# A new order of issue for an attention kernel, with 13 dummy products on TensorE in place of 24

**Profile.** One profiled execution on the slowest core, in us unless ns is written; L12 is line 12 of the kernel. 1 busy time (PEld: TensorE's weight loads), 2 busy tenths in 40 slices (PEclk: granted clock), 3 DMA queues, 4 the chain that ended last, 5 costly groups with the idle time before them and its releaser, 6 DMA issues.

```text
span 167.0 us, 3218 instructions; the slowest of 8 cores (165.5 to 167.0 us)
## 1 busy us (share of the span) xinstructions
PE 155.8 (93%) x965; PEld 111.8 (67%) x965; DVE 116.0 (69%) x322; ACT 106.4 (64%) x260; POOL 80.1 (48%) x154
## 2 busy tenths in 40 slices
PE   4999999988999997899999999999999999999970
PEld 3889778855899875386475647565666747588850
DVE  2857898999983796736888789977277571310794
ACT  0863975176632678888999899686989948710000
POOL 6074506999679566544433588222036443030311
PEclk9999999999999999789999999999999999999996
DMA  3889707900008701018068322826080000000033
GB/s 78 250 235 270 238 18 255 59 0 2 4 8 162 90 5 31 2 31 249 2 91 196 80 80 67 181 71 187 8 184 32 4 4 2 0 0 4 0 123 129
DMA packets 8771, 14.32 MB, mean 86 GB/s; under 512 B 1307, under 2 KB 2160, under 8 KB 8754
## 3 DMA queue, kind: packets, MB, share of 16 engines
q1 hardware_dynamic: 8710, 14.11, 35.3%
q10 hardware_dynamic: 44, 0.01, 0.0%
HBM read 12.11 MB, written 1.09 MB: 79 GB/s over the span
## 4 chain that ended last, share of the span: by engine, by line
PE 70%; DVE 16%; issue 6%; POOL 2%; ACT 1%; DMA 1%; DVEq 1%; ACTq 0%; POOLq 0%
PE ps_o L812 10%; PE ps_pt L787 10%; PE ps_g L827 7%; PE ps_s L777 5%; PE ps_s L827 5%; PE ps_s L653 4%; PE ps_s L778 4%; PE ps_s L731 4%; PE ps_g L731 3%; PE ps_o L731 3%; PE ps_g L700 3%; PE ps_pt L797 2%; DVE xt_lo L1452 2%; PE ps_g L756 2%; DVE pts L1423 2%
## 5 line engine op out<-in xcount | busy, mean ns | idle before, releaser
L1546 DVE CUSTOM_DVE_ANT_0 pr<-ps_s,tb,nsn 128x512 f32<-128x512 f32 (+1 forms) x64 | 33.5, 547 | 14.5 <-PE ps_s L778 13.5
L1051 ACT ACTIVATE pr<-pr,mn 128x512 f32<-128x512 f32 (+1 forms) x64 | 35.1, 551 | 0.3
L787 PE MATMUL ps_pt<-ident,pr 128*128 128x128 f32 x160 | 23.2, 278 | 0.1
L787 PEld LDWEIGHTS ps_pt<-ident,pr 128*128 128x128 f32 x160 | 18.4, 142 | 7.1 <-ACT pr L1051 3.1
L812 PE MATMUL ps_o<-pts,v 128*64 128x512 f32 (+3 forms) x128 | 21.6, 448 | 0.2 <-DVE pts L1561 0.2
L777 PE MATMUL ps_s<-ka,qa 128*128 128x512 f16 (+1 forms) x64 | 18.7, 306 | 1.3 <-DVE mn L1546 1.3
L778 PE MATMUL ps_s<-kb,qb 65*128 65x512 f16 (+1 forms) x64 | 18.7, 304 | 0.0
L1188 POOL TENSOR_TENSOR rq<-qssg,half 128x8 f32<-128x8 f32 x8 | 14.1, 1773 | 5.8 <-DVE qssg L1480 5.6
L1064 ACT ACTIVATE pts<-ps_pt 128x512 f32<-128x512 f32 x24 | 13.8, 591 | 4.4 <-PE ps_pt L787 3.9
L1241 POOL TENSOR_TENSOR dn<-nsn,mn 128x4 f32<-128x4 f32 x16 | 3.1, 198 | 21.9 <-DVE mn L1546 21.9
L777 PEld LDWEIGHTS ps_s<-ka,qa 128*128 128x128 f16 x64 | 6.3, 99 | 10.9 <-DVE mn L1546 5.3
(11 more groups left out here) (272 smaller groups left out, 399.8 us busy)
## 6 DMA issues: line engine op xcount, KB each, us to landing
tb<-bias_rows SPq DMA_DIRECT2D x8, 512.0 KB, 5.3
xs<-x SPq DMA_DIRECT2D x8, 256.0 KB, 4.8
qa<-L_cond_Wq SPq DMA_DIRECT2D x4, 512.0 KB, 13.1
xs<-L_cond_Wout SPq DMA_DIRECT2D x4, 512.0 KB, 6.2
pr<-L_cond_w SPq DMA_DIRECT2D x2, 512.0 KB, 7.5
qb<-qa SPq DMA_DIRECT2D x7, 128.0 KB, 2.2
out<-xs SPq DMA_DIRECT2D x3, 256.0 KB, 2.1
wkv_in<-L_cond_Wkv SPq DMA_DIRECT2D x1, 256.0 KB, 14.1
```

The lines of the kernel that those rows point to most:

```text
L787: mm = pe.transpose(ps_pt[n % 2][:, col + (t - b) * P:col + (t - b + 1) * P], pr[:, slot(p, h), S_AT[t] + (t - b) * P:S_AT[t] + (t - b + 1 ...
L1051: act.activation(e, e, ACT.Exp, bias=mn[:, s, t:t + 1], scale=-1.0, accum_out=rs[:, s, t:t + 1]).then_inc(exp_done, 1)
L1546: dve.tensor_tensor_reduce(pr[:, s, S_AT[t]:S_AT[t] + S_N[t]], ps_s[i % SBANKS][:, 0:S_N[t]], tb[p % 2][:, h, 0:S_N[t]], 1.0, nsn[:, t, 2 ...
```

**Old kernel.**

| what | before |
|---|---|
| time, two runs | 168.11 and 185.69 us, median 176.9 us |
| time of the profiled execution | 168.8 us |
| its span (slowest core; all cores) | 167.0 us (165.5 to 167.0) |
| mean granted TensorE clock of the cores | 0.982 to 1.000 |
| TensorE (PE) busy | 155.8 us, 93% of the span, 965 products |
| VectorE (DVE), ScalarE (ACT), GpSimd (POOL) busy | 116.0, 106.4, 80.1 us |
| share of the chain that ended last | PE 70%, DVE 16%, issue 6%, POOL 2% |

**Task.**

```python
def ln(x, g, eps=1e-05):
    mean = x.mean(axis=-1, keepdims=True)
    var = ((x - mean) ** 2).mean(axis=-1, keepdims=True)
    return (x - mean) * jax.lax.rsqrt(var + eps) * g
def rel_pos_bias(n, w0, b0, g0, w1, b1, g1, w2, b2, dtype):
    pos = jnp.arange(-n + 1, n, dtype=dtype)[:, None]
    h = jax.nn.silu(ln(pos @ w0 + b0, g0))
    h = jax.nn.silu(ln(h @ w1 + b1, g1))
    h = h @ w2 + b2
    ...
xn = ln(x, g_norm)
q = (xn @ Wq).reshape(b, n, HEADS, DIM_HEAD).transpose(0, 2, 1, 3)
kv = xn @ Wkv
...
q = l2norm(q) * q_scale
k = l2norm(k) * k_scale
sim = jnp.einsum('bhid,bjd->bhij', q, k) * SCALE + attn_bias   # causal and padding masks
attn = jax.nn.softmax(sim, axis=-1)
out = jnp.einsum('bhij,bjd->bhid', attn, v)
...
return x + ln(out @ Wout, g_out)
```

**Modification.** The list has 762 entries in place of 773. Eleven warm_up entries are gone, all of them from warm_up:13 on; the 13 that are left stand elsewhere. add_b1 comes straight after turn_roots. The lead of every engine is reordered: stats_x and mean_x of x stand before scale_net on VectorE, for instance, and lo_wq:3 goes from GpSimd to VectorE. In the pairs of heads the same entries come in a slightly other order, and ten small copies and subtractions (drain, lo_out) go to another of the engines that can do them. The dummy product writes to another bank. Nothing else is added or left out. The diff, cut to the lead and the bank:

```diff
-    line_net:0 warm_up:0 fill:0 small_constants:0 drain_vectors:0 turn_vectors:0 sign_b1:0 warm_up:1 warm_up:2 root_null_key:0
-    root_net:0 fill:1 fill:2 lo_w1:0@gpsimd mean_net:0 sums_net:0 warm_up:3 warm_up:4 stats_x:0 centre_net:0 moments_by_part:0
-    moments_net:0 warm_up:5 warm_up:6 warm_up:7 turn_vectors:1 rest_net:0 warm_up:8 warm_up:9 warm_up:10 cast_null:0 warm_up:11
-    warm_up:12 warm_up:13 stats_x:1 split_net:0 null_key:0 guard_net:0 scale_null_key:0 split_b1:0 stats_x:2 mean_x:0 scale_net:0
-    mean_x:1 drain_ends:0 scale_net:1 drain_vectors:1 stats_x:3 mean_x:2 scale_net:2 mean_x:3 scale_net:3 drain_cast:0 root_x:0
-    fill_ones:0 lo_hidden:0 turn_roots:0 warm_up:14 warm_up:15 turn_ends:0 warm_up:16 warm_up:17 warm_up:18 warm_up:19 warm_up:20
-    warm_up:21 warm_up:22 warm_up:23 add_b1:0 add_b1:1 add_b1:2 add_b1:3 null_key_weights:0 line_net:1 line_net:2 line_net:3 hi_w1:0
-    hi_hidden:0 hi_hidden:1 hi_hidden:2 hi_w1:1 hi_hidden:3 silu_net:0 hi_wq:0 hi_wq:1 silu_net:1 silu_net:2 hi_wq:2
-    place_null_value:0 hidden_product:0 hidden_product:1 normalise_x:0 normalise_x:1 normalise_x:2 normalise_x:3 lo_w1:1@vector
-    lo_hidden:1 lo_wq:0@vector lo_hidden:2 lo_wq:1@vector lo_wq:2@gpsimd lo_x:0 lo_x:1 lo_x:2 lo_hidden:3 hidden_low:0 hidden_low:1
-    turn_x:0 hidden_low:2 hidden_low:3 turn_x:1 turn_x:2 turn_x:3 hidden_low:4 hidden_low:5 hidden_low:6 hidden_low:7
-    hidden_product:2 hidden_product:3 hidden_low:8 hidden_low:9 hidden_low:10 hidden_low:11 hidden_low:12 hidden_low:13
-    hidden_low:14 hidden_low:15 lo_wq:3@gpsimd null_key_weights:1 null_key_weights:2 null_key_weights:3 root_hidden:0 root_hidden:1
-    root_hidden:2 root_hidden:3 hi_x:0 silu_net:3 hi_wq:3 hi_x:1 hi_x:2 hi_x:3 hi_wo:0 hi_wq:4 project_q:0 project_q:1 lo_x:3
-    null_weights:0 null_weights:1 stats:0 stats:1 mean:0 mean:1 stats:2 stats:3 mean:2 mean:3 null_weights:2 centre:0 centre:1
...
+    sign_b1:0 small_constants:0 root_null_key:0 line_net:0 drain_vectors:0 fill:0 root_net:0 lo_w1:0@gpsimd sums_net:0 centre_net:0
+    moments_by_part:0 stats_x:0 stats_x:1 warm_up:0 warm_up:1 warm_up:2 warm_up:3 turn_vectors:0 warm_up:4 turn_vectors:1 mean_net:0
+    warm_up:5 warm_up:6 moments_net:0 warm_up:7 warm_up:8 warm_up:9 warm_up:10 rest_net:0 turn_ends:0 warm_up:11 warm_up:12
+    cast_null:0 turn_roots:0 split_net:0 null_key:0 mean_x:0 guard_net:0 drain_vectors:1 scale_null_key:0 split_b1:0 stats_x:2
+    mean_x:1 stats_x:3 drain_cast:0 mean_x:2 mean_x:3 scale_net:0 scale_net:1 scale_net:2 root_x:0 drain_ends:0 fill_ones:0
+    scale_net:3 lo_hidden:0 normalise_x:0 add_b1:0 add_b1:1 add_b1:2 add_b1:3 null_key_weights:0 line_net:1 line_net:2 hi_w1:0
+    line_net:3 hi_hidden:0 hi_hidden:1 hi_hidden:2 hi_wq:0 silu_net:0 silu_net:1 hi_hidden:3 silu_net:2 silu_net:3 hi_wq:1 hi_w1:1
+    normalise_x:1 lo_hidden:1 lo_wq:0@vector normalise_x:2 normalise_x:3 lo_wq:1@vector lo_wq:2@gpsimd lo_hidden:2 lo_w1:1@vector
+    lo_hidden:3 lo_x:0 lo_x:1 null_weights:0 hidden_product:0 hidden_product:1 hidden_low:0 hidden_low:1 hidden_low:2 hidden_low:3
+    hidden_low:4 turn_x:0 turn_x:1 turn_x:2 turn_x:3 hidden_low:5 hidden_product:2 hidden_low:6 hidden_low:7 hidden_product:3
+    hidden_low:8 hidden_low:9 hidden_low:10 hidden_low:11 hidden_low:12 hidden_low:13 hidden_low:14 hidden_low:15 null_key_weights:1
+    null_key_weights:2 null_key_weights:3 null_key_weights:4 root_hidden:0 root_hidden:1 root_hidden:2 fill:1 root_hidden:3 hi_x:0
+    hi_x:1 hi_x:2 hi_wq:2 place_null_value:0 place_null_value:1 hi_wq:3 hi_wq:4 hi_wq:5 hi_wo:0 hi_x:3 hi_wq:6 hi_wq:7
+    place_null_value:2 project_q:0 project_q:1 lo_x:2 null_weights:1 lo_wq:3@vector stats:0 stats:1 mean:0 stats:2 mean:1 mean:2
+    lo_x:3 stats:3 null_weights:2 mean:3 centre:0 centre:1 centre:2 centre:3 null_key_weights:5 null_key_weights:6
+    null_key_weights:7 sum_q:0 null_weights:3 null_weights:4 null_weights:5 null_weights:6 sum_q:1 null_weights:7 turn_hidden:0
+    turn_hidden:1 turn_hidden:2 turn_hidden:3 square_q:0 silu:0 silu:1 silu:2 silu:3 square_q:1 table_product:0 scale_q:0
...
@@ -650,7 +648,7 @@
                 if n == 0:
                     pe.wait_ge(net_zero, 1)
                     pe.wait_ge(id_made, 1)
-                pe.matmul(net_banks[0][:, 0:P], avg[:], ident[:], start=True, stop=True)
+                pe.matmul(ps_o[:, 0:P], avg[:], ident[:], start=True, stop=True)
             def hidden_product(k):
```

More of the change, by code:

```diff
@@ L71 @@
-    hidden_low:14 hidden_low:15 lo_wq:3@gpsimd null_key_weights:1 null_key_weights:2 null_key_weights:3 root_hidden:0 root_hidden:1
-    root_hidden:2 root_hidden:3 hi_x:0 silu_net:3 hi_wq:3 hi_x:1 hi_x:2 hi_x:3 hi_wo:0 hi_wq:4 project_q:0 project_q:1 lo_x:3
-    null_weights:0 null_weights:1 stats:0 stats:1 mean:0 mean:1 stats:2 stats:3 mean:2 mean:3 null_weights:2 centre:0 centre:1
-    centre:2 centre:3 null_key_weights:4 null_key_weights:5 null_key_weights:6 null_key_weights:7 null_weights:3 null_weights:4
@@ L75 @@
[L75 to L111, removed]
@@ L112 @@
-    add_bias:46 add_bias:47 denominator:10 lo_out:3@gpsimd spread:10 denominator:11 out:8 scores:44 scores:45 pv:12 pv:13 pv:14
-    scores:46 turn:29 turn:30 scores:47 scores:48 out:9 out:10 scale_out:4 hi_out:3 hi_out:4 null_exponent:11 drain:32@vector
-    drain:33@scalar turn:31 turn:32 scores:49 scores:50 turn:33 turn:34 spread:11 exponent:48 drain:34@scalar exponent:49
-    exponent:50 exponent:51 exponent:52 exponent:53 pv:15 scores:51 scores:52 scores:53 scores:54 pv:16 pv:17 add_bias:48
@@ L116 @@
-    add_bias:49 add_bias:50 add_bias:51 invert:10 add_bias:52 lo_out:4@gpsimd lo_out:5@gpsimd null_distance:12 invert:11 add_bias:53
-    add_bias:54 add_bias:55 scale_out:5 add_bias:56 null_distance:13 denominator:12 null_distance:14 denominator:13 spread:12
-    denominator:14 turn:35 scores:55 scores:56 turn:36 drain:35 drain:36@scalar drain:37@vector add_bias:57 invert:12 hi_out:5
-    exponent:54 exponent:55 out:2 out:3 scores:57 scores:58 turn:37 turn:38 add_bias:58 exponent:56 drain:38@scalar null_exponent:12
@@ L120 @@
-    exponent:57 null_exponent:13 out:4 turn:39 turn:40 scores:59 scores:60 add_bias:59 add_bias:60 invert:13 add_bias:61 add_bias:62
-    drain:39@scalar null_exponent:14 exponent:58 drain:40@vector add_bias:63 exponent:59 drain:41 exponent:60 spread:13 pv:18
-    scores:61 scores:62 scores:63 pv:19 turn:41 turn:42 pv:20 out:5 out:16 turn:43 exponent:61 exponent:62 null_exponent:15
-    exponent:63 drain:42@scalar drain:43@scalar drain:44@scalar hi_out:6 out:11 turn:44 turn:45 null_distance:15 denominator:15
@@ L124 @@
-    spread:14 spread:15 drain:45@scalar drain:46@scalar hi_null:0 drain:47 invert:14 invert:15 scale_out:6 turn_null:0 pv:21 turn:46
-    turn:47 pv:22 pv:23 out:6 out:12 out:17 out:24 out:13 lo_out:6@vector lo_out:7@gpsimd lo_null:0 scale_out:7 stats_out:0
-    mean_out:0 stats_out:1 centre_out:0 mean_out:1 centre_out:1 out:18 out:14 out:19 out:7 out:20 out:25 out_null:0 out:15
-    out_null:1 out:21 out:22 out:26 out:23 out_null:2 stats_out:2 mean_out:2 out:27 out:28 out:29 out:30 out:31 centre_out:2
@@ L128 @@
-    add_residual:0 add_residual:1 add_residual:2 stats_out:3 mean_out:3 centre_out:3 root_out:0 root_out:1 root_out:2 hi_out:7
-    root_out:3 add_residual:3 out_null:3
+    sign_b1:0 small_constants:0 root_null_key:0 line_net:0 drain_vectors:0 fill:0 root_net:0 lo_w1:0@gpsimd sums_net:0 centre_net:0
+    moments_by_part:0 stats_x:0 stats_x:1 warm_up:0 warm_up:1 warm_up:2 warm_up:3 turn_vectors:0 warm_up:4 turn_vectors:1 mean_net:0
+    warm_up:5 warm_up:6 moments_net:0 warm_up:7 warm_up:8 warm_up:9 warm_up:10 rest_net:0 turn_ends:0 warm_up:11 warm_up:12
@@ new lines @@
+    turn_hidden:1 turn_hidden:2 turn_hidden:3 square_q:0 silu:0 silu:1 silu:2 silu:3 square_q:1 table_product:0 scale_q:0
+    place_mask:0 scale_q:1 project_q:2 project_q:3 turn_q:0 keys_values:0 keys_values:1 turn_q:1 lo_wkv:0 sum_q:2 sum_q:3
+    lo_wq:4@vector finish_table:0 root_q:0 root_q:1 scale_q:2 lo_wq:5@vector lo_wq:6@vector take_kv:0 scale_q:3 lo_q:0@gpsimd
+    lo_q:1@gpsimd scale_k:0 lo_wo:0@vector lo_q:2@vector lo_k:0 lo_q:3@vector root_q:2 root_q:3 lo_wq:7@gpsimd hi_q:0 hi_wkv:0
@@ new lines @@
+    square_q:2 hi_q:1 place_null_value:3 square_q:3 hi_q:2 square_k:0 drain_q:0 hi_wo:1 square_k:1 hi_q:3 copy_k:0 square_q:4
+    drain_q:1 project_q:4 project_q:5 turn_k:0 turn_q:2 turn_q:3 square_q:5 drain_k:0 sum_q:4 sum_q:5 lo_wo:1@vector scale_q:4
+    root_k:0 null_scores:0 null_scores:1 root_q:4 root_q:5 null_scores:2 null_scores:3 lo_q:4@gpsimd root_q:6 first_pair:0 scale_q:5
+    project_q:6 drain_q:2 drain_q:3 hi_q:4 drain_v:0 square_q:6 exponent:0 exponent:1 exponent:2 exponent:3 exponent:4
@@ new lines @@
+    null_distance:0 null_distance:1 flip_v:0 scores:0 scores:1 scores:2 scores:3 scores:4 null_values:0 scores:5 null_scores:4
```

(44 more changed lines are left out.)

**Forecast.** VectorE was taken to limit the lead, and a full TensorE the rest: 1.9 us plus 1.3 us less 0.7 us made 2.5 us, 168.1 - 2.5 = 165.6 us, stated as 165.8 us; 163.8 to 168.2 us in 8 cases of 10.

**After the run.** The changed kernel took 168.18 us (median of 43 runs) beside 168.88 us for the kernel before (median of 42). So the change gains 0.4%, some 0.6 us, and not the forecast 1.4%. The profiled execution took 167.53 us, with a span of 165.7 us.

A forecast was written before the change was run, and what follows sets the result against it.

The forecast's parts named there:

- The step that failed: Lead, TensorE: only one small product, taken as 0.3 us, between root and transposes, so they begin near 10.6 us, 1.9 us earlier.
- The root was ready at 10.34 us, and dummies held it back until 12.51 us.: Lead, TensorE: roots ready at 10.34 us, but their transposes began at 12.51 us, after six records of dummies.
- TensorE's hidden products start 4 us earlier, and that is not kept.: Hidden layer: products can start some 4 us earlier, not kept, as VectorE is the limit before the hidden layer's transposes.
- 1.3 us for statistics moved into VectorE's wait, less 0.7 us for one low part moved to it.: Lead, VectorE: statistics of x in its earlier wait gain about 1.3 us; a low part from GpSimd gives back 0.7 us.
- What the lead gains reaches the end.: Behind the lead: TensorE is full, 19.80 of 20 us, so nearly all of the 2.5 us reaches the end.
- the reordering of the pairs: Pairs of heads, behind the lead: their new order was counted as zero.
- the forecast's sum: Lead: VectorE's gains less the part moved to it, so that the lead ends 2.5 us earlier.
- The clock, the way to the other side.: First 32 hidden products: lower TensorE clock adds 7.4 us, less 4 us: 171.5 us; slower by over 2% given 0.06.

**Why the prediction was wrong.**

**The main cause.** The changed kernel puts turn_ends, a product of two columns, ahead of the transposes of the root. These are the four products on which VectorE's scaling, and so the hidden layer, hangs. turn_ends waits for a transfer of 0.5 KB, vec<-cond. TensorE ran its products in the order of the list, so the transposes waited for that landing too: TensorE stood idle 1.52, 1.81 and 2.07 us on the three slowest cores. With turn_ends moved behind b1's products and all else kept, the kernel took 0.9874 of the time before, where the change took 0.9962. With turn_ends moved ahead in the old order alone, it took 1.0125. So this wait took some 1.5 us (0.9962 - 0.9874 of 168.9 us) of about 2.1 us that the rest of the change brings (0.0126 of 168.9 us).

The Trainium skill says it of TensorE's queue on the page "PSUM — Partial Sum Buffer", section "Engine vs sequencer instructions": matmuls start and complete in program order. The traces agree: on core 3 the root was ready at 10.79 us and its transposes came third behind turn_ends, at 12.80 us.

**What the net gain was made of.** Of these 2.1 us only some 1.4 us is the lead's, the first 38 us up to the transposes of the hidden layer. In 21 of 29 runs of the kernel before, the slowest core had a mean granted clock of 0.981 or 0.982, and these runs took 168.9 us; in the profile such a core was 1.4 us longer than its like, with the clock at 0.93 and 0.90 from 60 to 80 us. The eight runs without such a slowest core took 168.0 us, the changed kernel 168.0 us (none of 40 with such a slowest core), and with turn_ends behind b1's products 166.7 us (none of 6). So the lead gained 1.4 us without the wait and about nothing with it, and the measured 0.6 us is as large as what the dip of the clock had cost. That the new order removed the dip is read from these runs and wasn't isolated. In the three kernels with the old order, with 24 dummies and with 13, the slowest core had such a clock in 30 of 44 runs. In the four kernels with the new order, with 13, 17 and no dummies, it had it in none of 60. Which part of the new order does it stays open.

**The step that failed.** The prediction said that in the new order only one small product stands between the root and its transposes, priced 0.3 us, so that they begin near 10.6 us, 1.9 us earlier. That was wrong in two ways: turn_ends was priced at its work and not at its wait, and it isn't the only one. In the list stand turn_ends, two dummies, the cast of the null key and then the transposes. In place of 0.3 us, it took 2.1 us from the start of turn_ends to the transposes on seven cores (10.68 to 12.80 us on core 3) and 1.2 us on core 5. turn_ends itself began between 8.80 and 10.94 us, after a wait of up to 2.07 us. The transposes began at 10.91 to 13.05 us, against 12.34 to 13.27 us before. The mean over the cores is 0.6 us earlier. Of the three slowest cores two gained 0.5 and 0.4 us, and the third lost 0.5 us. I read the diff for what it takes out of TensorE's list and not for what each entry that is left waits for. The old trace could not show this wait, since the landing was long past at 14.23 us, where turn_ends stood.

**The root was ready at 10.34 us, and dummies held it back until 12.51 us.** Right, but worth less than it looked. Leaving out the eleven dummies in the old order gave 0.9957, 0.7 us. In the new order the root was ready at 10.79 us, 0.45 to 0.6 us later on six of the cores. TensorE's first dummies and a second transpose now stand ahead of the mean of the net; with all dummies gone and turn_ends behind, the transposes began at 10.45 us on most cores.

**TensorE's hidden products start 4 us earlier, and that is not kept.** Right that it is not kept. The first hidden product came 1.4 us earlier on core 1 and 4.7 us earlier on core 5, and the hidden transposes, the products that end the lead, 0.02 and 2.0 us.

**1.3 us for statistics moved into VectorE's wait, less 0.7 us for one low part moved to it.** Too much once the root is early. From the root's transposes to the hidden ones it took 25.8 us before (mean of the cores) and 25.5 us with turn_ends behind: 0.3 us and not 0.6. In the changed kernel it took 25.2 us, 0.6 us less than before, but there the other engines had the wait of TensorE in which to get ahead. The low part that moved took VectorE 1.17 us on core 3 and 1.78 us on core 6, not 0.7. Once the root is early the other engines come forward as limits, here GpSimd: its stretch from 26.6 to 33.4 us lies in core 3's chain.

```profile
26.03 0.53 ACT wq_hi L960
...
26.62 1.30 POOL wq_lo L469
27.92 1.27 POOL rb L1215
...
30.45 1.71 POOL pr L1215
32.15 1.25 POOL of L1215
33.40 0.16 POOL zve L1190
```

These are pieces of the chain of waits of the changed kernel (start, us, what). A GpSimd that had been idle 10.5 us starts when TensorE's transposes of x and ScalarE's copies let it, and then works without a gap until the sum that the hidden layer's root needs.

**What the lead gains reaches the end.** Right. From the hidden transposes to TensorE's last product it took 122.3 us before on all cores with an open clock and 122.1 to 122.2 us after. So on such cores the reordering of the pairs, which the forecast counted as zero, was worth 0.1 us. The dip of the clock, absent in the new order, was worth more, some 0.7 us on average. With turn_ends behind, the kernel gained 2.1 us, near the 2.5 us of the forecast's sum. That closeness is in part luck, since only 1.4 us of it came from the lead.

**The clock, the way to the other side.** The forecast gave this as what could make the kernel slower: all 32 of the first hidden products at the lower level. The mechanism was there, on fewer products, and cost nothing that can be measured. With the dummies gone, 8 to 14 of these 32 took 0.43 us each and the others 0.23 us (0.20 us more, where the forecast had 0.23 us), the two levels of 1.2 and 2.4 GHz, while before all 32 ran at the upper. The granted clock in the profile's rows reads 0.50 for such a stretch only where the level had first risen and then fell; where it had not yet risen the rows read 1.00, and the level is to be read from the pace of like products:

```profile
17.72 1.05 PE L661 MATMUL ps_s<-wo_lo,ot_hi 128*128 128x512 f32 x2
18.57 1.05 PE L661 MATMUL ps_pt<-wo_lo,ot_hi 128*128 128x512 f32 x2
...
26.45 0.64 PE L661 MATMUL ps_s<-wo_lo,ot_hi 128*128 128x512 f32 x2
26.92 0.62 PE L661 MATMUL ps_pt<-wo_lo,ot_hi 128*128 128x512 f32 x2
```

On this timeline of core 3 of the changed kernel, two products start 0.85 us after the two before them early on, and 0.46 us later. The Trainium skill gives starts 426.7 ns apart for 512 columns at 1.2 GHz and 215.7 ns at 2.4 GHz ("TensorE: Matmul & The Clock Gate", section "Wait — 56ns, not 53.3ns?"). The trace agrees at the lower level, with 0.43 us, and stands a little higher at the upper, with 0.23 us. With turn_ends behind and every dummy gone, the kernel took 0.9884, beside 0.9874 with 13 of them. With four more dummies in the wait of the changed kernel, no hidden product was slow on two cores, and their hidden transposes began at 36.67 and 37.19 us, no earlier than on cores with slow ones. TensorE came out of the slow stretch early enough, since other engines set when the hidden transposes began. What a lead with less of that slack would pay wasn't tried.

**What to carry to other kernels.**

When an order of issue is changed, write beside every entry that comes ahead of a critical one what it waits for, and when this comes on the slowest core; an entry that had slack where it stood shows no wait in the old trace. A product that needs a small transfer, put ahead of the critical work of an engine that runs in order while big loads fill the DMA engines, cost 1.5 us here; behind that work TensorE didn't wait for it. Read all cores: here the hidden layer came 1.5 to 2.2 us earlier on four of them, and 0.0 to 0.7 us on the three that set the time. And ask of many runs what set the slowest core before: a gain on a pair of profiles can match the measured one and come from another place.

**What the runs showed of the hardware.**

- A transfer of 0.5 KB, vec<-cond, issued at 3.98 us on cores 0, 2, 4 and 6 and at 4.34 us on the others, was waited for until 9.4 to 10.9 us on six cores of the changed kernel, and until 12.22 us on a core of another run, which is 5 to 8 us. On two cores it had landed by 8.8 or 8.95 us. In that time the DMA engines were busy with the loads of x and of the weights, 1.08 and 0.91 of the two stretches from 8 to 12 us on core 3. It was issued by ScalarE's queue and the big loads by SyncE's. The Trainium skill says that transfers issued by different engines run on the same 16 DMA engines and interleave ("DMA: Bandwidth & Descriptors", section "Issuing engines are not separate DMA queues"). The trace is in keeping with it, as the shares were near 1 while the small transfer was under way; that the loads are what held it up wasn't tested. Why cores 1, 3 and 7 got theirs latest in the profiled execution stays open. In 35 of 40 runs of the changed kernel the slowest core was one of 1, 3, 5 and 7, those that issue it later.
- TensorE's pace rose at 14 to 18 us before, and at 17 to 22 us in the changed kernel, though its records stood nearly without a gap from about 4 us on in the first and, but for the wait, in the second. With no dummy at all, and gaps of 0.6 to 1.6 us in their place, it rose at 17 to 21 us. On one core of the changed kernel and on five with turn_ends behind, it also rose at 9 to 10 us and fell back between 12 and 14 us. What decides the moment wasn't isolated.
- In the profile before, the granted clock of cores 1 and 4 reads 0.93 from 60 to 70 us and 0.90 from 70 to 80 us, and each was 1.4 us longer than the other cores from the hidden transposes on. In 21 of 29 runs of that kernel the slowest core had the mean clock of those two, 0.981 or 0.982. What sets the dip off wasn't isolated.
